# Row sums of the adjacency taken by four 32-column matmuls per loaded tile

### What does this kernel compute?

```python
h = relu(layernorm(x))
# layer 0; layer 2 has the same form without the relu
A = adj + eye(N)
D = 1.0 / sqrt(sum(A, axis=1))
x = x + relu((A * D[:, None] * D[None, :]) @ (h @ W0) + b0)
# layer 1: hyperbolic map of h to t, then adj @ t, norms and tanh
# layer 3: x = x + relu(adj @ (h @ W3))
```

### Which lines change?

The sums of all 36 tiles up to and on the diagonal move to TensorE and are taken from the loaded tile itself, in plain float32, before the split. The four blocks of 512 columns of a tile go through four matmuls with 32 columns of ones each, and each writes its own 32 partitions of one PSUM bank; VectorE copies the bank out, and the `deg` matmuls weigh it with 1/32. The VectorE additions (`rows`, `add_rows`) and the matmuls on `hi` and `lo` are gone. The adding of the identity to a diagonal tile now waits for that tile's matmuls, and a tile's slot is free when both its split and its row sum are done. The order of tiles and of the first loads is new; layer 1 has seven whole tiles in place of eleven; nine of the 28 pieces are reduced on VectorE in place of ten.

```diff
-BY_ADDING = {(4, 2), (5, 1), (7, 1), (7, 6)}
+GROUP = P // TILES
...
 SPLIT_ORDER = """
-    10:0p 00:0p 30:0p 20:0p 31:0p 11:0p 21:0p 41:0p 50:0p 22:0p 51:0p 52:0p 32:0p 40:0p 42:0p 60:0e 63:0e 33:0p 61:0e 43:0p
+    40:0p 30:0p 00:0p 10:0p 31:0p 20:0p 11:0p 21:0p 41:0p 50:0p 51:0p 22:0p 42:0p 60:0e 32:0p 52:0p 61:0e 33:0p 62:0e 43:0p
...
 FIRST_ORDER = """
-    00 30 0.0 0.1 0.2 0.3 11 0.4 0.5 0.6 10 1.0 1.1 1.2 1.3 1.4 1.5 20 2.0 31 2.1 21 2.2 2.3 22 41 2.4 50 32 52 51 3.0 3.1
-    33 42 40 3.2 3.3 60 63 43 61 4.0 62 4.1 4.2 71 44 70 5.0 53 54 72 55 5.1 66 64 65 73 74 76 6.0 75 77
+    0.0 30 0.1 0.2 00 40 0.3 0.4 0.5 0.6 50 1.0 1.1 1.2 1.3 1.4 10 1.5 11 31 2.0 41 2.1 20 21 2.2 2.3 22 2.4 51 3.0 3.1 42
+    52 60 3.2 32 33 3.3 61 4.0 62 4.1 43 63 4.2 44 70 74 54 53 5.0 55 5.1 64 6.0 73 66 71 65 72 76 75 77
...
-WHOLE_AT = {(1, 2), (1, 4), (1, 5), (2, 2), (2, 3), (2, 4), (3, 4), (4, 0), (4, 4), (7, 0), (7, 1)}
+WHOLE_AT = {(0, 5), (1, 2), (1, 5), (2, 0), (2, 4), (3, 0), (4, 5)}
...
-BY_VECTOR = {(0, 0), (0, 2), (0, 4), (0, 6), (1, 1), (1, 3), (2, 1), (2, 4), (4, 0), (4, 1)}
+BY_VECTOR = {(0, 2), (0, 3), (1, 0), (1, 2), (1, 4), (1, 5), (2, 1), (3, 1), (5, 1)}
...
                 if name == "row_sum":
                     i = which[0]
-                    if i:
-                        dve.wait_ge(rows_added, i + 1)
-                        dve.wait_ge(unit_used, 2 * SUMMED[i][-1] + 2)
-                        nc.vector.tensor_tensor(row_part[i % SUM_BANKS][:], row_part[i % SUM_BANKS][:], row_ps[i % SUM_BANKS], ALU.add).then_inc(rows_summed, 1)
+                    dve.wait_ge(rows_taken, count("PE", "rows", SUMMED[i][-1]))
+                    if i >= SUM_BANKS:
+                        dve.wait_ge(deg_ready, i - SUM_BANKS + 1)
+                    nc.vector.tensor_copy(row_part[i % SUM_BANKS][:], row_ps[i % SUM_BANKS]).then_inc(rows_summed, 1)
...
-                if g in SUMMED[i]:
-                    if g == SUMMED[i][0] and hh == 0 and i > SUM_BANKS:
-                        pe.wait_ge(rows_summed, i - SUM_BANKS)
-                    for t in range(2):
-                        for part_of in (hs, ls):
-                            last = nc.tensor.matmul(row_ps[i % SUM_BANKS], mean_r[:], part_of[:, t * SLAB:(t + 1) * SLAB],
-                                                    start=g == SUMMED[i][0] and hh == 0 and t == 0 and part_of is hs,
-                                                    stop=g == SUMMED[i][-1] and hh == 1 and t == 1 and part_of is ls)
...
+            def take_rows(g):
+                i = TILE_ORDER[g][0]
+                n = ("tile", g)
+                pe.wait_ge(landed[SLOT[n]], 16 * lap(n))
+                if g == SUMMED[i][0] and i >= SUM_BANKS:
+                    pe.wait_ge(rows_summed, i - SUM_BANKS + 1)
+                for t in range(TILES):
+                    to = row_ps[i % SUM_BANKS][t * GROUP:(t + 1) * GROUP, :]
+                    last = nc.tensor.matmul(to, ones[:, 0:GROUP], raw[:, SLOT[n], t * SLAB:(t + 1) * SLAB],
+                                            start=g == SUMMED[i][0], stop=g == SUMMED[i][-1])
+                last.then_inc(rows_taken, 1)
```

More of the change, by code:

```diff
@@ new lines @@
+    40:0p 30:0p 00:0p 10:0p 31:0p 20:0p 11:0p 21:0p 41:0p 50:0p 51:0p 22:0p 42:0p 60:0e 32:0p 52:0p 61:0e 33:0p 62:0e 43:0p
+    63:0e 70:0e 44:0p 53:0p 54:0p 74:0e 64:0e 55:0p 73:0e 65:0e 66:0e 75:0e 46:0e 77:0e 45:0e 67:0e 34:0e 56:0e 47:0e 26:0e
+    76:0e 72:0e 57:0e 36:0e 71:0e 25:0e 37:0e 35:0e 16:0e 23:0e 24:0e 05:0e 27:0e 14:0e 17:0e 13:0e 01:0e 12:0e 06:0e1p
+    05:1p 67:1p 15:0e 17:1p 15:1p 04:0e1p 07:0e1p 14:1p 03:0e1p 02:0e 35:1p 02:1p 36:1p 57:1p 56:1p 16:1p 25:1p 34:1p 46:1p
+    27:1p 24:1p 37:1p 12:1p 13:1p 23:1p 26:1p 45:1p 47:1p 10:1e 00:1e 22:1e 01:1e 11:1e 33:1e 32:1e 21:1e 20:1e 30:1e
@@ new lines @@
+    50:1e2p 31:1e 44:1e 40:1e2p 41:1e2p 42:1e2p 51:1e2p 43:1e 55:1e 43:2p 52:1e2p 74:1e 60:1e 53:1e2p 66:1e 76:1e 70:1e
+    54:1e 61:1e 65:1e 54:2p 30:2p 63:1e2p 64:1e2p 62:1e 72:1e 75:1e2p 65:2p 73:1e2p 72:2p 71:1e 77:1e 76:2p 61:2p 10:2p
+    74:2p 60:2p 71:2p 70:2p 62:2p 66:2e 46:2e 44:2e 67:2e 57:2e 47:2e 32:2p 55:2e 77:2e 25:2e 56:2e 31:2p 11:2e 22:2e 13:2e
+    16:2e 14:2e 23:2e 45:2e 34:2e 21:2p 33:2e 20:2p 12:2e 37:2e3p 24:2e 36:2e 35:2e3p 27:2e 26:2e 24:3p 15:2e 17:2e3p 26:3p
+    27:3p 23:3p 34:3p 15:3p 25:3p 14:3p 06:2e3p 36:3p 02:3p 03:2e3p 01:2e 13:3p 04:2e3p 00:2e 07:2e 05:2e 02:2e 47:3p 46:3p
@@ L62 @@
+    07:3p 67:3p 45:3p 16:3p 54:3e 53:3e 05:3p 62:3e 64:3e 61:3e 01:3p 56:3p 52:3e 12:3p 66:3e 31:3e 57:3p 32:3e 65:3e 55:3e
+    60:3e 30:3e 22:3e 50:3e 51:3e 33:3e 43:3e 77:3e 76:3e 71:3e 41:3e 20:3e 44:3e 40:3e 73:3e 74:3e 42:3e 75:3e 11:3e 70:3e
+    21:3e 72:3e 00:3e 10:3e 63:3e
 """
 FIRST_ORDER = """
-    00 30 0.0 0.1 0.2 0.3 11 0.4 0.5 0.6 10 1.0 1.1 1.2 1.3 1.4 1.5 20 2.0 31 2.1 21 2.2 2.3 22 41 2.4 50 32 52 51 3.0 3.1
-    33 42 40 3.2 3.3 60 63 43 61 4.0 62 4.1 4.2 71 44 70 5.0 53 54 72 55 5.1 66 64 65 73 74 76 6.0 75 77
+    0.0 30 0.1 0.2 00 40 0.3 0.4 0.5 0.6 50 1.0 1.1 1.2 1.3 1.4 10 1.5 11 31 2.0 41 2.1 20 21 2.2 2.3 22 2.4 51 3.0 3.1 42
@@ L95, in tile_at @@
     return next(g for g, t in enumerate(TILE_ORDER) if t[:2] == (i, c) and layer in [j for j, _ in t[2]])
-SUMMED = [[g for g, t in enumerate(TILE_ORDER) if t[0] == i and t[3] and t[:2] not in BY_ADDING] for i in range(SLABS)]
-ADDED = [[g for g, t in enumerate(TILE_ORDER) if t[0] == i and t[3] and t[:2] in BY_ADDING] for i in range(SLABS)]
-ADDING = {g for tiles in ADDED for g in tiles}
-WHOLE_AT = {(1, 2), (1, 4), (1, 5), (2, 2), (2, 3), (2, 4), (3, 4), (4, 0), (4, 4), (7, 0), (7, 1)}
+ROW_TILES = [[(i, c) for _, i, c in first_loads() if _ == "tile" and i == r] for r in range(SLABS)]
+SUMMED = [[tile_at(i, c, 0) for i, c in tiles] for tiles in ROW_TILES]
+SUMMING = [g for tiles in SUMMED for g in tiles]
+WHOLE_AT = {(0, 5), (1, 2), (1, 5), (2, 0), (2, 4), (3, 0), (4, 5)}
 WHOLE = {g for g, (i, c, jobs, _) in enumerate(TILE_ORDER) if [layer for layer, _ in jobs] == [1] and (i, c) in WHOLE_AT}
@@ L196, in whole_uses @@
     return max([2 * g + 2 for g in WHOLE if TILE_ORDER[g][1] == c], default=0)
-US = dict(hi=1.02, lo=1.2, stats0=1.5, ln0=1.3, h0=1.64, rows=2.1, eye=1.8, row_sum=0.9, deg=1.0, deg1=0.2, dpow=1.5, part=0.6,
+US = dict(hi=1.02, lo=1.2, stats0=1.5, ln0=1.3, h0=1.64, rows=1.1, eye=1.8, row_sum=0.9, deg=1.0, deg1=0.2, dpow=1.5, part=0.6,
           sum=0.7, hT=0.6, times_w=1.1, m=2.1, dot=0.2, turn_h=0.7, hyp1=0.2, hyp1pow=1.7, hypm=0.2, hypmpow=1.7, hyp2=1.9, logs=0.4,
@@ L203 @@
           tanh=1.5, stats=1.5, ln=1.8, h=1.7, send=0.1, turn=1.2, x=1.9, s_hi=0.65, s_lo=0.7)
-JOB, WHOLE_JOB, SUMS, LOAD, LANDS_AFTER, FIRST_ISSUE, HANDOVER, POW = 1.36, 1.82, 0.91, 2.5, 2.1, 2.6, 0.06, {1: 1.3, 2: 1.7, 3: 2.3, 4: 2.9}
-IN_LINE = {"piece", "add_rows", "stats0", "ln0", "rows", "row_sum", "deg", "deg1", "dpow", "sum", "turn", "relu", "postpow", "post", "tanh", "x",
+JOB, WHOLE_JOB, LOAD, LANDS_AFTER, FIRST_ISSUE, HANDOVER, POW = 1.36, 1.82, 2.5, 2.1, 2.6, 0.06, {1: 1.3, 2: 1.7, 3: 2.3, 4: 2.9}
+IN_LINE = {"piece", "stats0", "ln0", "row_sum", "deg", "deg1", "dpow", "sum", "turn", "relu", "postpow", "post", "tanh", "x",
            "stats", "ln", "h", "turn_h", "hT", "times_w", "m", "dot", "send"}
@@ L259, in plan @@
                 step("ACT", load, ("landed", load), us=sum(0.2 + (b - a) / 1130 for _, _, a, b in runs))
[L260 to L266, removed]
+        for n, g in enumerate(SUMMED[i]):
+            step("PE", ("rows", g), ("landed", ("tile", g)), *([("rows", SUMMED[i][n - 1])] if n else []),
+                 *([("row_sum", i - SUM_BANKS)] if i >= SUM_BANKS and not n else []))
+        step("DVE", ("row_sum", i), ("rows", SUMMED[i][-1]), *([("deg", i - SUM_BANKS)] if i >= SUM_BANKS else []),
+             *[("piece", i, k) for k in range(len(PIECES[i]))])
         step("PE", ("deg", i), ("row_sum", i), *([("deg1", i - 1)] if i else []))
@@ L275, in plan @@
         if eye:
-            step("POOL", ("eye", g), ("rows", i) if jobs[0][0] == 0 else ("landed", load))
+            step("POOL", ("eye", g), ("rows", g) if jobs[0][0] == 0 else ("landed", load))
         for u in (2 * g, 2 * g + 1):
@@ L292, in plan @@
                     after.append(("part" if old[2] == "part" else "sum", *old[:2]))
-            if g in SUMMED[i] and i > SUM_BANKS and g == SUMMED[i][0]:
-                after.append(("row_sum", i - SUM_BANKS))
-            step("PE", ("unit", u), *after, us=WHOLE_JOB if g in WHOLE else JOB * len(jobs) + (SUMS if g in SUMMED[i] else 0.0))
+            step("PE", ("unit", u), *after, us=WHOLE_JOB if g in WHOLE else JOB * len(jobs))
     for layer in range(LAYERS):
@@ L414, in plan @@
         end(name, free[e] + (0.2 if e == "PE" else 0.0), e)
-        if name[0] == "lo" and name[1] % 2 and (name[1] // 2 not in ADDING or ("add_rows", name[1] // 2) in ended):
+        if name[0] == "lo" and name[1] % 2 and (name[1] // 2 not in SUMMING or ("rows", name[1] // 2) in ended):
```

(32 more changed lines are left out.)

### What did one profiled run look like?

How to read it: one execution, slowest core, us unless ns; L and a number is a source line. 1 busy time by engine, 2 the same in 40 slices (tenths; PEclk the granted TensorE clock), 3 DMA queues, 4 the chain that set the end, 5 groups by cost and what they waited for, 6 DMA issues and landing times.

```text
span 883.0 us, 10939 instructions
## 1 busy us (share of the span) xinstructions
PE 811.4 (92%) x3604; PEld 648.6 (73%) x3604; DVE 768.5 (87%) x1336; ACT 661.9 (75%) x1075; POOL 181.7 (21%) x176
## 2 busy tenths in 40 slices
PE   0099999999888899999999999989999999999998
PEld 0077788888676677678678788767788887888886
DVE  5678999999988897698898887899899899999996
ACT  3586966767898766788787877977677778787773
POOL 2212213440331302200321112145323012000000
PEclk9999999999999999999999999999999999999999
DMA  9999999888566765899889886989768989999981
GB/s 355 410 410 422 380 402 412 328 329 330 194 241 241 280 238 199 333 352 371 335 322 336 326 324 245 348 328 371 286 238 298 378 297 362 373 384 382 393 311 60
DMA packets 41097, 285.34 MB, mean 323 GB/s; under 512 B 4560, under 2 KB 4688, under 8 KB 6864
## 3 DMA queue, kind: packets, MB, share of 16 engines
q1 hardware_dynamic: 39888, 282.54, 83.4%
q10 hardware_dynamic: 1152, 2.10, 0.6%
HBM read 282.53 MB, written 2.10 MB: 322 GB/s over the span
## 4 chain that ended last, share of the span: by engine, by line
PE 52%; DVE 19%; DMA 10%; ACT 8%; issue 5%; POOL 4%; SPq 1%; ACTq 0%; DVEq 0%; POOLq 0%
PE acc L1134 16%; PE acc L1137 15%; PE acc L1136 15%; DVE lo L790 10%; DMA raw<-adj_rows 5%; DMA raw<-adj_tiles 3%; ACT hi L638 3%; PE acc L1128 2%; DMA x<-x_rows 2%; ACT h L661 2%; POOL raw L1250 2%; DVE stats L809 1%; PE m_ps L1110 1%; POOL ln_scale L1229 1%; DVE relu_o L829 1%
## 5 line engine op out<-in xcount | busy, mean ns | idle before, releaser
L790 DVE TENSOR_TENSOR lo<-raw,hi 128x1024 fp32r<-128x1024 f32 x456 | 547.8, 1237 | 55.9 <-ACT hi L638 44.9
L638 ACT CAST hi<-raw 128x1024 fp32r<-128x1024 f32 x456 | 469.8, 1050 | 139.5 <-PE acc L1137 121.4
L1134 PE MATMUL acc<-hi,s_hi 128*128 128x512 f32 x980 | 392.1, 400 | 18.7 <-DVE lo L790 8.3
L1137 PE MATMUL acc<-hi,s_lo 128*128 128x512 f32 x980 | 383.6, 391 | 0.0
L1136 PE MATMUL acc<-lo,s_hi 128*128 128x512 f32 x980 | 383.4, 391 | 0.0
L1134 PEld LDWEIGHTS acc<-hi,s_hi 128*128 128x128 f32 x980 | 184.8, 189 | 68.5 <-DVE lo L790 17.5
L1137 PEld LDWEIGHTS acc<-hi,s_lo 128*128 128x128 f32 x980 | 184.7, 188 | 39.5
L1136 PEld LDWEIGHTS acc<-lo,s_hi 128*128 128x128 f32 x980 | 184.8, 189 | 38.5 <-issue 1.9
L1229 POOL TENSOR_TENSOR ln_scale<-var_eps,minus_half 128x4 f32<-128x4 f32 x24 | 38.7, 1614 | 232.4 <-DVE minus_mean L819 232.4
L1250 POOL TENSOR_TENSOR raw<-raw,ident 128x128 f32<-128x128 f32 x64 | 61.4, 990 | 116.6 <-DVE o_sb L803 53.8
L661 ACT ACTIVATE h<-x,ln_bias,ln_scale 128x128 f32<-128x128 f32 x128 | 52.7, 484 | 39.1 <-POOL ln_bias L1231 38.6
(11 more groups left out here) (138 smaller groups left out, 542.0 us busy)
## 6 DMA issues: line engine op xcount, KB each, us to landing
raw<-adj_tiles SPq DMA_DIRECT2D x239, 1024.0 KB, 6.3
raw<-adj_rows SPq DMA_DIRECT2D x28, 1024.0 KB, 11.4
x<-x_rows SPq DMA_DIRECT2D x8, 256.0 KB, 9.7
out_rows<-x ACTq DMA_DIRECT2D x8, 256.0 KB, 2.6
w<-weights SPq DMA_DIRECT2D x1, 256.0 KB, 3.1
bias<-biases SPq DMA_DIRECT2D x1, 192.0 KB, 3.3
```

The costliest lines, as they stand in the source:

```text
L638: nc.scalar.copy(hi[:, NO[u] % SPLIT, :], raw[:, SLOT[n], hh * UNIT:(hh + 1) * UNIT]).then_inc(hi_ready, 1)
L790: nc.vector.tensor_tensor(lo[:, NO[u] % SPLIT, :], src, hi[:, NO[u] % SPLIT, :].bitcast(FP32), ALU.subtract).then_inc(lo_ready, 1)
L1134: nc.tensor.matmul(acc[bank][:], s_hi[layer % 2][:, j, :], a, start=run not in started, stop=False)
L1137: last = nc.tensor.matmul(acc[bank][:], s_lo[layer % 2][:, j, :], a, start=False, stop=ends)
```

### What were the times without the change?

| what | before |
| --- | --- |
| median of three runs | 885.36 us (883.37 to 887.92) |
| the profiled execution, its own time | 884.72 us |
| its span in the profile | 883.0 us |
| PE (TensorE matmul) busy | 811.4 us, 92% |
| DVE (VectorE) busy | 768.5 us, 87% |
| ACT (ScalarE) busy | 661.9 us, 75% |
| POOL (GpSimd) busy | 181.7 us, 21% |
| HBM read | 282.53 MB, 322 GB/s over the span |
| chain that ended last, by engine | PE 52%, DVE 19%, DMA 10%, ACT 8%, issue 5% |

### What was predicted before the run?

TensorE was taken to bound the kernel from about 45 us, after waiting for loads. Savings of 2 + 3 + 3, about 8 us, and a microsecond for VectorE's relief gave 876 us, between 867 and 907.

### Faster or slower?

Change in run time: -0.8%.

| what | before | after |
| --- | --- | --- |
| median | 884.87 us of 8 runs (882.9 to 887.92) | 877.32 us of 8 runs (876.36 to 881.8) |
| ratio, 95% interval | | 0.992 (0.9899 to 0.9941) |
| span of the profiled execution | 883.0 us | 874.6 us |
| PE busy | 811.4 us | 806.0 us |
| PE idle (span less busy) | 71.6 us | 68.6 us |

The kernel is faster by 0.8%. Of the 8.4 us between the two spans, 5.4 are TensorE work that is gone and 3.0 are TensorE idle time that is gone.

What follows compares the result with a forecast made beforehand.

Steps and rivals of the forecast that it cites:

- The step that decides the sign: Row sums on TensorE: a tile's four plain float32 matmuls run side by side, some 1.1 us a tile, 40 us for 36.
- the rival: Row sums: a matmul's two records run in turn, only neighbours overlap; 2.1 us a tile, about 905 us; slower given 0.32.
- 14 us for savings: In the rival's 905 us: the idle start and other savings take some 14 of 34 us more TensorE work.
- TensorE's time in the sums: Row sums on TensorE: 192 fp32r matmuls go, 42 us; 36 tiles of plain float32 sums add 40 us; 2 us less.
- Four whole tiles turned into split ones: Layer 1: four tiles become split ones, saving TensorE 4 x (3.4 - 12 x 0.22), 3 us.
- Sums in the idle start: Kernel start: some first row sums fall into TensorE's idle time, no longer waiting for the split; about 3 us.
- VectorE's relief: VectorE: 40 additions go, 28 us, eight subtractions come, 10 us; counted as a microsecond of the kernel's time.

### Why was the prediction right?

The forecast was 876 us, by a sum of four terms; the kernel took 877.32 us against 884.87 before. The step that decides the sign, that the four matmuls of a tile overlap, was right. Of the four terms one came out as forecast, and three did not as they were meant, so that the nearness of the total is in part luck.

- **Main cause: the sums of 36 tiles now cost TensorE no more than those of 24 did, because the four 32-column matmuls of a tile run at once, and VectorE is rid of its 40 additions.** A tile's eight records hold TensorE for 0.99 us, about 1.2 us with the wider steps at both edges. With the same matmuls on all 128 columns, under the same plan, a tile took 3.4 us and the kernel 949.51 us (one run). With the new sums alone, under the old order of tiles, it took 880.13 us: 4.7 of the 7.6 us gained, by the medians. The forecast had put the overlap as its likelier case, at 1.1 us a tile; the rival, that only neighbours overlap (2.1 us a tile, 905 us), did not happen. Its 905 us took off 14 us for savings, of which the other terms of the forecast give only 7.
- **TensorE's time in the sums.** Forecast 2 us less; in the run with the new sums alone TensorE's busy time fell by 2.6 us, from 811.4 to 808.8.
- **Four whole tiles turned into split ones.** Forecast 3 us less TensorE time; from the run with the new sums alone to the changed kernel the busy time fell by another 2.8 us, to 806.0. The sum took this as 3 us of the kernel's time, and as time it is not seen: these tiles belong to layer 1, and from the first output of layer 0 to the end the changed kernel takes 665.8 us (874.6 - 208.8), and with the new sums under the old order 664.0 us (878.8 - 214.8). What came back in time came ahead of that output.
- **Sums in the idle start.** Forecast 3 us, as row sums that run there because they no longer wait for the split. In the first 44 us row sums hold TensorE for 3.9 us in place of 2.1, 1.8 us more. With the new sums alone they held it for 7.7 us. TensorE's idle time over the whole span fell by 1.6 us in that run and by 3.0 in the changed kernel, where the products of layer 0 start at 41.55 us in place of 45.66; with the new sums alone they started at 45.47. So this earlier start goes with the new order and not with the sums.
- **VectorE's relief was mis-sized.** The forecast gave one microsecond for 28 us less of additions, less 10 us of added subtractions. These subtractions did not come (456 in both kernels, as four fewer tiles are loaded), and VectorE's busy time fell by 30.1 us, from 768.5 to 738.4. Leaving 32 of the 40 additions, 22 us, out of the kernel before gave 1.4 us (ratio 0.997 to 0.9999). Putting additions of constants back into layer 0 of the changed kernel cost 3.3 us for 15.5 us of VectorE's busy time, and 7.6 us, the whole gain, for 23.2 us that went on up to 302 us. So the relief was worth little while TensorE carried the old sums, and more behind the change. The additions put back lay elsewhere than those taken out, so this is no exact price.
- **The new order** had no term of its own in the forecast, beyond the whole tiles. It goes with 2.8 us between the medians (880.13 and 877.32), with intervals that overlap (ratios 0.992 to 0.9956 and 0.9899 to 0.9941). The old sums under nearly the same order took 916.17 us: that order is no gain for sums that wait for the split.

What stays open: how the 4.7 us of the new sums divide between TensorE's time and VectorE's relief, since neither gave them alone; and how the 2.8 us of the new order divide between the whole tiles, the four loads fewer, and the order of the loads. No run took these apart.

### What carries over to other kernels?

A reduction over partitions by ones needs only one output column, and here four of them on 32-column groups cost TensorE 0.99 us where they took 3.4 us on all columns: before moving such work to VectorE, or leaving it there, price it that way. Relief on an engine that stands just behind the busiest one can be worth little until the busiest one is relieved, and then more (here 1.4 us for 22 us, and 3.3 us for 15.5 us); measure it in both kernels. An instruction's duration is not what it costs its engine: the constants put back lasted 0.28 us each and added 0.19 us each to VectorE's busy time. Work that can read the loaded data itself, and not what other engines made of it, leaves the order of the rest freer: here the new sums gained under both orders, and the old sums lost 31 us under nearly the new one. When tiles move from one form to another, count loads and splits anew: here four whole tiles became split ones, and the subtractions stayed at 456.

### What did the runs show of the hardware?

The two records of one plain float32 matmul use the same columns, and yet the eight records of four column groups ended within 1.07 us, where eight on all columns took a step of 0.43 us each. The weight loads of 32 columns last 0.11 us against 0.19 us for 128, and eight of them went through in 0.16 us. On VectorE a small addition between two subtractions overlapped both by about 0.08 us: 80 additions of 0.285 us raised its busy time by 15.5 us, 0.19 us each.

In its start the changed kernel runs for a while at TensorE's lower clock. Stretches of the kernel after (us, busy us and instructions of PE, PEld, DVE, ACT and POOL, granted PE clock, DMA share, GB/s):

```profile
60.00:64.00 4.00, 1.45 (x14) 0.44 (x18) 2.64 (x7) 2.35 (x4) 3.19 (x3) 1.00 1.01 414
64.00:68.00 4.00, 2.45 (x12) 1.36 (x5) 2.90 (x6) 2.71 (x8) 0.00 (x0) 0.59 1.01 422
68.00:70.00 2.00, 2.00 (x6) 1.52 (x6) 0.79 (x2) 1.29 (x2) 0.00 (x0) 0.50 1.00 418
70.00:72.00 2.00, 2.00 (x9) 1.08 (x11) 2.00 (x2) 1.79 (x3) 0.00 (x0) 0.62 1.04 434
72.00:74.00 2.00, 2.00 (x14) 1.11 (x7) 2.00 (x3) 0.91 (x1) 0.00 (x0) 1.00 1.03 406
```

TensorE stood idle for 2.5 of the 4 us from 60 us on and for 1.5 of the next 4; then the granted clock was 0.50, the lower of the two levels (1.2 GHz), until shortly before 72 us. In that time products started every 0.43 us, and every 0.23 us behind it; from 66.4 to 71.7 us that is some 12 products at 0.2 us more each, 2.4 us by estimate. In the kernel before the granted clock of these stretches was 1.00, with TensorE busy 18.8 us of the 20 from 56 to 76 us. With the new sums under the old order it was 0.57 from 60 to 64 us, behind a stretch of 4 us with TensorE busy 2.1, so this does not come from the new order alone. No run took this idle time away.
